# The first pair's first two products as fp32 matmuls of W's words, with the blocks of W in another order in SBUF

### What does this kernel compute?

```python
x = x + einsum('bct,bcd->bdt', x, w0[cond])
base = einsum('btd,od->bto', x, W)
logits = einsum('btd,ed->bte', x, Wr) + 5.0 * one_hot(lang)      # 8 experts
gates = softmax over the top 2 of logits, 0 elsewhere
h = einsum('btd,erd->bter', x, A)
x = x + base + 2.0 * einsum('bter,bte,eor->bto', h, gates, B)
```

### Which lines change?

- In the first pair, M1 and M2 of pass 0 take the unsplit fp32 words of their blocks of W (B11 and B21), 8 fp32 matmuls each. Their left side is x's block in fp32, multiplied by W's scale on ScalarE and put into slots of `comb` that are free until S4 and S1 are made.
- The blocks lie in `wall` in the order T2, T1, T3, T4, B22, B11, B21. The pieces keep the order of address, so B11's and B21's are the last eight of 28; the second pair's M1 and M2 wait for them.
- T1 to T4 are made in halves, each waiting for its own chunks; W's chunks and x's halves are loaded in another order.
- `THROUGH` is empty, so the new `across` functions are not used, and `low_done` waits for `w_low_in` alone.
- The lists of steps of all engines for pairs 0 to 2 are in another order; the loop from pair 3 on is the same.

```diff
+LIE = [T2, T1, T3, T4, B22, B11, B21]
         def words(j):
-            return wall[:, KH * j + 4:KH * j + 4 + KH, :].bitcast(F32)
+            at = KH * LIE.index(j) + 4
+            return wall[:, at:at + KH, :].bitcast(F32)
+        a_scaled = {j: comb[:, s].rearrange("p k h n -> p (k h n)").bitcast(F32) for j, s in ((A11, S4), (A12, S1))}
...
@@ product @@
-                    if f == 0 and q == 0 and k % 2 == 0:
-                        pe.wait_ge(w_low_in, 4 * j + k // 2 + 1)
-                    tile = wall[:, KH * j + k, :]
+                    if f == 0 and q == 0 and j in (M1, M2):
+                        if k == 0:
+                            pe.wait_ge(scaled_in, 1 + (j == M2))
+                        mm = nc.tensor.matmul(into[:], a_scaled[j][:, k * P:(k + 1) * P], words(j)[:, k, :],
+                                              start=(k == 0), stop=(k == KH - 1), skip_group_check=True)
+                        continue
+                    if f == 0 and q == (1 if j in (M1, M2) else 0) and k % 2 == 0:
+                        low_done(pe, 4 * LIE.index(j) + k // 2)
+                    tile = wall[:, KH * LIE.index(j) + k, :]
@@ TensorE's list @@
-            product(0, 0, M1, {2: lambda: turn_gated(0, 2, 3)})
-            product(0, 0, M2, {1: lambda: route(1)})
-            product(0, 0, M6, {6: lambda: turn_gated(1, 2, 3)})
-            product(0, 0, M5, {4: lambda: turn_x(2, 2, 3), 5: lambda: spread_x(2)})
-            product(0, 0, M7)
+            layer0(1, range(0, 3))
+            turn_w(2, 2, 0)
+            spread_w(2)
+            product(0, 0, M1, {1: lambda: layer0(1, (3,)), 6: lambda: turn_gated(0, 2, 3)})
+            product(0, 0, M2, {4: lambda: route(1)})
+            product(0, 0, M6, {7: lambda: turn_gated(1, 2, 3)})
+            product(0, 0, M5, {5: lambda: turn_x(2, 2, 3)})
+            product(0, 0, M7, {3: lambda: spread_x(2)})
@@ ScalarE @@
+            def scale_a1(j):
+                act.wait_ge(w_scale_in, 3)
+                act.wait_ge(full_in, 2 * j + 2)
+                nc.scalar.activation(a_scaled[j], f11 if j == A11 else f12, ACT.Copy, scale=w_scale[:, W0:W0 + 1]
+                                     ).then_inc(scaled_in, 1)
...
             split_a2(0)
-            pieces(0, 5)
+            scale_a1(A11)
+            scale_a1(A12)
             exponentials(0)
-            pieces(5, 1)
             split_s3(0)
-            pieces(6, 3)
             split_a22(0)
-            pieces(9, 1)
             split_gated(0)
-            pieces(10, 2)
+            pieces(0, 2)
@@ VectorE's list @@
-            low_a21(0)
-            pieces(0, 2)
-            make_s3(0)
-            make_t3()
-            pieces(2, 2)
-            gates(0)
-            pieces(4, 1)
-            make_s1(0)
-            pieces(5, 2)
-            low_s3(0)
-            pieces(7, 3)
-            make_s2(0)
-            pieces(10, 2)
-            split_gated(0)
-            make_s4(0)
-            split_s2(0)
+            find_back(0)
+            make_t3(0)
+            make_t3(1)
+            gates(0)
+            make_s3(0)
+            make_s1(0)
+            low_s3(0)
+            pieces(0, 2)
+            make_s2(0)
+            pieces(2, 2)
+            split_gated(0)
+            split_s2(0)
+            gates(1)
+            top_x(2)
+            make_s4(0)
+            pieces(4, 1)
...
+            pieces(15, 13)
             split_a1(1)
             finish12(0, 0)
```

More of the change, by code:

```diff
@@ L226, in cond_resid_kernel @@
         w_low_in = sem("w_low_in")
+        across_made = sem("across_made")
+        across_in = sem("across_in")
+        diag_w_in = sem("diag_w_in")
+        scaled_in = sem("scaled_in")
         next_bound_in = sem("next_bound_in")
@@ L254, in cond_resid_kernel, with low_done @@
         c22_in = sem("c22_in")
+        THROUGH = ()
+        def low_done(engine, n):
+            across = sum(1 for m in THROUGH if m <= n)
+            if n + 1 - across:
+                engine.wait_ge(w_low_in, n + 1 - across)
+            if across:
+                engine.wait_ge(across_in, 2 * across)
         block = ctx.enter_context(nc.Block())
@@ L343, in _, with load_b, await_ids @@
+            def load_b():
+                sp.dma_start(b_words, bT).then_inc(b_in, 16)
+            def await_ids():
+                sp.wait_ge(ids_in, 16)
+            sp.dma_start(ids[0:1, 0, :], cond.rearrange("(a b) -> a b", a=1)).then_inc(ids_in, 16)
+            load_half(0, 0)
+            load_half(0, 1)
+            load_lang()
+            await_ids()
+            load_half(1, 0)
             load_matrix(0)
-            load_x(1)
+            load_half(1, 1)
             load_matrix(1)
-            sp.dma_start(a_words.rearrange("p (k n) -> p k n", n=ER), aT.rearrange("(k p) n -> p k n", p=P)
-                         ).then_inc(a_in, 16)
+            load_a()
@@ L348, in _ @@
+            load_chunk(3)
             load_chunk(0)
             load_chunk(1)
-            sp.dma_start(ids[:, 1, :], lang.rearrange("(a b) -> a b", a=1).to_broadcast([P, B])).then_inc(lang_in, 16)
+            load_b()
+            load_chunk(4)
+            load_chunk(6)
             load_chunk(2)
[L352 to L355, removed]
+            load_matrix(2)
             load_half(2, 0)
-            load_matrix(2)
@@ L358, in _ @@
             load_half(2, 1)
-            spill(0, S1)
-            spill(0, A22)
[L361 to L366, removed]
+            load_chunk(7)
+            load_chunk(5)
+            load_half(3, 0)
+            load_matrix(3)
+            load_half(3, 1)
+            spill(0, A12)
+            spill(0, S2)
+            spill(0, A11)
+            spill(0, S4)
+            spill(0, S3)
@@ L382, in _ @@
-            spill(1, S1)
-            spill(1, S3)
+            load_half(5, 1)
+            spill(1, A22)
+            spill_gated(0)
+            store12(0, 0)
+            load_matrix(6)
+            spill(1, A11)
             load_half(6, 0)
             spill(1, A12)
-            load_matrix(6)
+            spill(1, S3)
             load_half(6, 1)
+            spill(1, S2)
+            spill(2, A11)
+            store11(0, 1)
             spill(2, A12)
-            spill(1, S2)
             spill(1, S4)
-            spill(1, A22)
@@ L392, in _ @@
-            store11(0, 1)
+            spill_gated(1)
             load_half(7, 0)
+            load_matrix(7)
+            spill(1, S1)
             load_half(7, 1)
             store21(0, 1)
[L396 to L399, removed]
+            load_matrix(8)
+            spill(2, A22)
+            store12(0, 1)
             load_half(8, 0)
             load_half(8, 1)
-            store12(0, 1)
-            spill(2, A22)
+            spill(2, S4)
@@ L404, in _ @@
+            load_matrix(9)
+            spill(2, S2)
             store22(0, 1)
-            load_matrix(8)
-            load_matrix(9)
             store11(0, 2)
             spill_gated(2)
-            spill(3, A11)
+            spill(2, S1)
+            spill(3, A12)
             load_half(9, 0)
             spill(2, S3)
+            spill(3, A11)
             load_half(9, 1)
-            spill(2, S4)
             store21(0, 2)
+            store12(0, 2)
             spill(3, S1)
+            store22(0, 2)
@@ L634, in product, with across, across_free @@
                 mm.then_inc(product_done, 1)
+            def across(n, c, into, before):
+                j, i = LIE[n // 4], n % 4
+                pe.wait_ge(diag_w_in, 1)
+                pe.wait_ge(w_high_in, n + 1)
+                if before:
+                    pe.wait_ge(across_in, before)
+                nc.tensor.matmul(into[:], diag_w, words(j)[:, 2 * i + c, :], start=True, stop=False)
+                nc.tensor.matmul(into[:], minus, wall[:, 2 * n + c, 0:NQ], start=False, stop=True
+                                 ).then_inc(across_made, 1)
+            def across_free(count):
+                pe.wait_ge(across_in, count)
             def turn_gated(b, x_before, w_before=4):
@@ L701, in _ @@
             spread_x(3)
-            product(0, 0, M4, {6: lambda: layer0(2, (2,))})
-            product(0, 0, M3, {2: lambda: layer0(2, (3,))})
+            product(0, 0, M4, {3: lambda: layer0(2, (2,))})
+            product(0, 0, M3, {3: lambda: layer0(2, (3,))})
             layer0(3, range(0, 2))
             route(2)
-            layer0(3, range(2, 4))
-            product(0, 1, M1, {3: lambda: turn_gated(2, 4, 3), 7: lambda: route(3)})
-            product(0, 1, M2, {2: lambda: turn_x(4, 3, 3), 4: lambda: spread_x(4), 6: lambda: turn_gated(3, 5, 3)})
+            layer0(3, (2,))
@@ L709, in _ @@
+            product(0, 1, M1, {3: lambda: layer0(3, (3,)), 5: lambda: route(3)})
+            turn_gated(2, 4, 3)
+            product(0, 1, M2, {2: lambda: turn_x(4, 3, 3), 3: lambda: spread_x(4), 4: lambda: turn_gated(3, 5, 3)})
             product(0, 1, M6)
```

(206 more changed lines are left out.)

156 lines of the change are left out of this document (78 added, 78 removed).

### What did one profiled run look like?

How to read it: one execution, slowest core, us unless ns; L and a number is a source line. 1 busy time by engine, 2 the same in 40 slices (tenths; PEclk the granted TensorE clock), 3 DMA queues, 4 the chain that set the end, 5 groups by cost and what they waited for, 6 DMA issues and landing times.

```text
span 1538.7 us, 22725 instructions
## 1 busy us (share of the span) xinstructions
PE 1466.4 (95%) x8904; PEld 763.9 (50%) x8904; DVE 684.3 (44%) x1558; ACT 560.7 (36%) x1013; POOL 106.4 (7%) x161
## 2 busy tenths in 40 slices
PE   3388999999999999999999999999999999999999
PEld 2245555555555565555565544444444444444444
DVE  4996668777876787787777410000000000000000
ACT  5575765556654656564655200000000000000000
POOL 0000000112111111111110000000000000000000
PEclk9699999999999999999999999999999999999999
DMA  9036665556555545564463393443443433443330
GB/s 328 35 105 206 231 210 193 184 166 201 169 177 170 194 153 179 179 200 144 159 201 132 106 368 128 127 127 126 125 124 123 124 125 126 127 126 125 124 122 34
DMA packets 89546, 242.47 MB, mean 158 GB/s; under 512 B 10306, under 2 KB 18242, under 8 KB 89186
## 3 DMA queue, kind: packets, MB, share of 16 engines
q1 hardware_dynamic: 79282, 209.50, 40.5%
q0 software_dynamic: 10160, 31.53, 7.0%
HBM read 135.74 MB, written 105.25 MB: 157 GB/s over the span
## 4 chain that ended last, share of the span: by engine, by line
PE 51%; DMA 1%; DVE 1%; ACT 0%; issue 0%; SPq 0%; ACTq 0%; DVEq 0%
PE bank_x L629 16%; PE bank_z L629 13%; PE raw L629 10%; PE bank_y L629 6%; PE ps_ra L565 1%; PE bank_x L583 1%; PE raw L547 1%; PE bank_z L583 1%; PE bank_y L583 1%; DMA out<-out_sb 1%; PE raw L583 1%; DMA w_spill<-wall 0%; DVE x_ring L1198 0%; DVE comb L1280 0%; DVE wall L1396 0%
## 5 line engine op out<-in xcount | busy, mean ns | idle before, releaser
L629 PE MATMUL bank_x<-wall,comb 128*128 128x512 f16 x2304 | 521.8, 381 | 5.1 <-DVE wall L1369 4.4
L629 PEld LDWEIGHTS bank_x<-wall,comb 128*128 128x128 f16 x2304 | 224.0, 98 | 268.0 <-issue 10.2
L629 PE MATMUL bank_z<-wall,comb 128*128 128x512 f16 x1536 | 343.3, 379 | 1.5 <-DVE comb L1296 1.1
L629 PEld LDWEIGHTS bank_z<-wall,comb 128*128 128x128 f16 x1536 | 149.6, 98 | 179.3 <-DVE comb L1296 1.6
L1355 DVE SCALAR_TENSOR_TENSOR out_sb<-bank_z,back,out_sb 128x512 f32<-128x512 f32 x32 | 24.0, 749 | 428.9 <-PE bank_z L583 428.9
L629 PE MATMUL bank_y<-wall,comb 128*128 128x512 f16 x768 | 174.9, 381 | 0.0
L629 PE MATMUL raw<-wall,comb 128*128 128x512 f16 x768 | 171.0, 379 | 2.1 <-ACT out_sb L912 2.1
L629 PEld LDWEIGHTS raw<-wall,comb 128*128 128x128 f16 x768 | 75.1, 98 | 92.9 <-issue 2.6
L629 PEld LDWEIGHTS bank_y<-wall,comb 128*128 128x128 f16 x768 | 73.2, 98 | 85.7 <-issue 1.7
L565 PE MATMUL ps_ra<-ra_parts,comb 128*128 128x136 f16 x1536 | 101.3, 228 | 12.4 <-DVE comb L1280 6.9
L501 POOL DMA_DIRECT2D w_spill<-wall x112 | 75.8, 679 | 510.2 <-DVE wall L1396 504.0
(11 more groups left out here) (166 smaller groups left out, 1272.1 us busy)
## 6 DMA issues: line engine op xcount, KB each, us to landing
x_spill<-comb SPq DMA_DIRECT2D x105, 512.0 KB, 3.9
comb<-x_spill SPq DMA_DIRECT2D x105, 512.0 KB, 3.4
x_ring<-x SPq DMA_DIRECT2D x64, 512.0 KB, 5.4
out<-out_sb SPq DMA_DIRECT2D x111, 256.0 KB, 4.2
w_spill<-wall POOLq DMA_DIRECT2D x112, 128.0 KB, 2.5
wall<-w_spill SPq DMA_DIRECT2D x7, 2048.0 KB, 10.0
wall<-wT SPq DMA_DIRECT2D x8, 1024.0 KB, 14.6
wall<-wT POOLq DMA_DIRECT2D x8, 1024.0 KB, 6.4
```

Of the source, the lines that this page charges most:

```text
L629: mm = nc.tensor.matmul(into[:], left, tile[:, right * NQ:(right + 1) * NQ], start=(opens and k == 0 and part + right == 0), stop=(k == KH ...
```

### How fast was the old version?

| | |
|---|---|
| median of 3 runs | 1541.46 us (1540.93 to 1544.95) |
| the profiled execution | 1540.63 us, span 1538.7 us |
| TensorE (PE) busy in the span | 1466.4 us, 95% |
| VectorE (DVE) busy | 684.3 us |
| ScalarE (ACT) busy | 560.7 us |

### What was expected?

TensorE was taken as nearly always busy after the first pairs, so only its early idle time could be won, with VectorE limiting that; some 8 us less a little for the new order gave net 7.5 us: 1534 us, range 1528 to 1541.

### What happened to the run time?

The edit saved 0.81% of the run time.

The changed kernel took 1529.7 us (median of 4 runs, 1528.56 to 1533.95) beside 1543.12 us for the kernel before (median of 4 runs): ratio 0.9919, 95% interval 0.9904 to 0.9935, so 12.5 us faster (microseconds won are worked out from the ratio here and below, not as a difference of medians). In a second measurement it took 1531.68 us, ratio 0.9930, interval 0.9908 to 0.9951, 10.8 us faster. The profiled executions took 1540.63 us before and 1533.95 us after; the latter is the slowest of its four.

What follows compares the result with a forecast made beforehand.

Steps and rivals of the forecast that it cites:

- some 8 us: At the second pair's routing: gain expected to remain after VectorE gives most of M3's 10 us back.
- VectorE's own waits: Up to the second pair's low parts VectorE's work stays the same; only its waits, such as 1.92 us, can go.
- M1 at about 58 us: First pair: M1 can start one scaling after W's scale, filling time while VectorE makes T3, the gates and S2.
- The forecast of 119 us instead of 127: Second pair's routing would start near 119 us instead of 127 us.
- M6 near 79 us, M3 10 us earlier: First pair: M6 should start near 79 us, not 91, and M3 end some 10 us earlier.
- most of the 10 us back: Second pair's low parts, ending at 125.6 us on VectorE and needed by the routing, limit what M3's earlier end gives.
- the fp32 products' extra cost: First pair's M1 and M2: 3.1 us more each, falling into TensorE's idle time unless half clock doubles it.
- The fp32 product's size: M1 and M2: 8 x 1.05 = 8.4 us per fp32 product, against 5.34 us for fp16.
- Half clock through both fp32 products, 1547 us: Rival: 2 x 16.8 us at half clock, M6 no earlier, new lists add waits in pairs 1 and 2; slower 0.11.

### Why the prediction came out right, and where its sum was off

The prediction was 1534 us (1528 to 1541), faster, a net gain of about 7.5 us. Measured were 12.5 us (ratio 0.9919) and, a second time, 10.8 us (0.9930). Direction and range hold; two terms of the sum do not, and a third number came near by luck.

- **The main cause.** The time is won at the point where TensorE and VectorE next meet, the routing of the second pair, which needs the low part of A11. It starts at 117.77 us of the span instead of 126.99 us, 9.2 us earlier, and a VectorE step in the last pair of pass 0, which prepares the scales of pass 1, comes 9.0 us earlier (863.4 us, not 872.4). Three amounts make up the 9.2 us. W's scale comes 3.4 us earlier (53.17 instead of 56.58 us) by the new start-up. VectorE needs 65.44 us instead of 68.84 us from the scale to the end of the second pair's split, 3.4 us less: 2.8 us by less idle time and 0.6 us by less work. And TensorE, which before came to that point 2.6 us after VectorE, now starts 0.2 us after it. With the new start-up alone (loads, T1 to T4 in halves, first-layer groups earlier) the kernel took 1538.4 us, 3.7 us less than before; with all the rest of the change and the old start-up 1536.55 us, 6.9 us less.
- **The fp32 products alone are worth nothing.** With them, the new order of blocks and the old lists the kernel took 1542.6 us, ratio 1.0002 (0.9989 to 1.0015). TensorE started M6 7.3 us earlier there and then stood 8.01 us, because VectorE came through its pieces no sooner; it ended the split at 128.28 us, 2.7 us later than before. The prediction gave this part "some 8 us", at a routing near 119 us, through VectorE's own waits. That was the mis-sized step: VectorE was idle only 6.0 us in that stretch (from W's scale to the end of the split) before, and still is 3.2 us in the changed kernel; with fp32 products and the old lists it was 8.3 us. The waits go in part, and only where VectorE's and ScalarE's lists are put in another order too.
- **The missing term.** The prediction had W's scale at its old place, with M1 at about 58 us. It came at 53.17 us instead of 56.58 us and M1 started at 54.65 us. The new start-up was in the diff and had no term in the sum; it measured 3.7 us alone. It is most of the 3.3 to 5 us by which the forecast fell short.
- **Luck in the routing's place.** The forecast of 119 us instead of 127 looks right beside the 117.77 us measured, but it was reached without the start-up. With the old start-up and all the rest of the change the routing started at 123.97 us, 3.0 us earlier than before and not 8. The start-up stood in for waits of VectorE that did not go.
- **M6 near 79 us, M3 10 us earlier.** M6 started at 75.61 us instead of 90.96 us, and M3 and its low-rank part ended at 115.5 us instead of 125.4 us. With the old start-up M6 started at 82.09 us, so the fill by itself was forecast 3 us too well.
- **Given back at the second pair's routing.** The prediction said that VectorE gives "most of the 10 us back" there and still kept 8 us; the two do not fit together. Of 15.4 us won at M6, 9.2 us were left at the routing; with the old start-up, of 8.9 us, 3.0 us, so its words were nearer than its number. That 9.0 us are still there at the end of pass 0 is less exact than it looks, as single traces of one kernel differ by up to 2 us on the way: a second trace of the changed kernel was 1.7 us behind the first from 149 us on and level with it again from 470 us on.
- **VectorE paces, TensorE does not.** 4.4 us more work on VectorE right behind W's scale moved the VectorE step in the last pair of pass 0 by 5.0 us. Leaving out 8 of the 16 fp32 matmuls, 7 us of TensorE work, moved it by 0.2 us. Both stand clear of the 2 us by which single traces differ. That the fp32 products' extra cost falls into idle time was right. The Trainium skill says in "Perfetto Trace Analysis", under "Optimization Strategy", that a kernel can have regimes in which the most-contended engine changes; these two runs show it for this stretch, with TensorE busy 96% of the whole span.
- **The fp32 product's size.** The prediction took 1.05 us for the four fp32 matmuls of a first-layer group and eight times that, 8.4 us, for a product, 3.1 us more than an fp16 one. But the recorded time of a row holds the tail of its last matmul, which overlaps the work behind it. From start to start such a group takes 0.89 us (110.58 to 111.47 us), four 128x512 fp32 matmuls 3.44 us (65.19 to 68.63 us), or 0.86 us each, and an fp16 product 5.18 us (102.19 to 107.37 us in the kernel before). An fp32 product at full clock is thus 6.9 us, 1.7 us more than an fp16 one. M2 took that; M1 took 8.7 us, as its first matmuls ran at half clock. As this time fell into idle time, the wrong size did not change the outcome. The Trainium skill ("FP8 and Floating Point Precision", "TensorE Precision Notes") counts four passes for true fp32. Four times the 0.216 us from start to start of an fp16 matmul is by that count an estimate of 0.86 us, and the trace agrees.
- **Half clock through both fp32 products, 1547 us.** This rival did not come: TensorE was granted 0.50 from 50 to 60 us and 1.00 from 60 to 70 us, after it had worked without a gap from 54.65 us.
- **Still open.** Which step of the new lists takes VectorE's waits away, and whether the new lists with fp16 products could do the same, was not tried; so it is not shown that the fp32 products are needed for the gain. Moving single steps of the old lists did not bring it: with the diagonal of a first-layer matrix early it took 1540.07 us (ratio 0.9987), with the second pair's split early as well 1544.5 us (1.0008), where TensorE waited 7.02 us for an evacuation on ScalarE. The 2 to 4 us by which the timed gain exceeds what the traces show are not explained.

### What carries over to other kernels?

Here a stretch in which TensorE idled on VectorE was not shortened by giving TensorE other work to start with: it came to the next wait sooner. Follow the engine that paces to the step where it next holds TensorE up, and count what the change takes from it up to there, idle time included. And price every part of a diff, the reordering of loads and lists too: here the part without a term in the sum was worth 3.7 us and the headline edit, without the lists, nothing.

### What did the runs show of the hardware?

A single stretch of half clock, long after the part that the change touches, costs a product 1.4 to 1.7 us, and it comes in some executions and not in others. The same product, right behind the same wait at the start of pass 1, in the two traces of the changed kernel, and then the kernel before:

```profile
915.50 7.03 PE L676 MATMUL raw<-wall,comb 128*128 128x512 f16 x24 [2.80 <-ACT out_sb L987]
```

```profile
915.72 5.34 PE L676 MATMUL raw<-wall,comb 128*128 128x512 f16 x24 [2.94 <-ACT out_sb L987]
```

```profile
923.76 5.34 PE L629 MATMUL raw<-wall,comb 128*128 128x512 f16 x24 [2.10 <-ACT out_sb L912]
```

The granted clock from 915 to 920 us is 0.67 in the first and 1.00 in the second. The first trace was 9.0 us ahead of the kernel before in the last pair of pass 0, and its span is 6.5 us shorter (1532.2 us, not 1538.7). The missing 2.5 us are here: 0.7 us of longer waiting for ScalarE (2.80 us, not 2.10) and 1.7 us of half clock. Differences of 2 us between single executions are therefore no evidence.

The time of an fp32 matmul follows its columns: from start to start 0.22 us at 128 columns (four in 0.89 us) and 0.86 us at 512 (four in 3.44 us). The recorded times of the same rows, 1.05 and 3.60 us, are each 0.16 us longer, and the tail weighs more in the short one; scaling up a short row overstates a long one.
